# A graph network's attention layers: softmax weights in two batches of chunks instead of three, with their pieces spread over the ticks

## The diff under test

The three batches of 32, 32 and 36 rows become two of 64 and 36. A piece is put into a tick only if the tick before has none. TensorE does its part of a piece a tick after the others. The plan's clock takes the slowest of three engines for each tick, and adds 2.5 us to a tick with nothing in it. The reciprocal of the softmax sum is taken after the transposes, from PSUM, over 128 partitions and two columns for each row, where it was taken over the batch's rows and 256 columns, and the two products move there with it.

```diff
-BATCHES = ((0, 32), (32, 64), (64, ROWP))
-READY = 96, 190, 290
-NODE_TIME = 2.6, 2.6, 3.4
-SUM_TIME = 2.6, 2.6, 5.0
+FIRST2 = (L - 1) * DG
+BATCHES = ((0, 64), (64, ROWP))
+READY = 172, 256
 HELD = 240
...
+def tick_time(layer, node, slots, piece):
+
+    late, last = node is not None and node >= FIRST2, layer == L - 1
+    pe = 2.2 * (node is not None) + 2.2 * slots
+    dve = (3.5 if late else 0.95) * (node is not None) + (5.6 if last else 3.35) * slots + 2.5 * piece
+    act = (3.3 if late else 1.65) * (node is not None) + (5.1 if last else 3.5) * slots
+    return max(pe, dve, act)
...
             w = None
-            if own and len(plan) > first + 1:
-                w = own.pop(0)
-            elif not own and pieces and at - begun >= READY[pieces[0][1]]:
-                w = pieces.pop(0)
+            if len(plan) > first + 1 and plan[-1][2] is None:
+                if own:
+                    w = own.pop(0)
+                elif pieces and at - begun >= READY[pieces[0][1]]:
+                    w = pieces.pop(0)
...
-            kind = min(L - 1, (m or 0) // DG)
-            at += NODE_TIME[kind] * (m is not None) + SUM_TIME[layer] * (i is not None)
-            if m is None and i is None and w is None:
-                plan.pop()
-                at = max(at + 1.0, begun + (READY[pieces[0][1]] if pieces else HELD))
+            at += tick_time(layer, m, i is not None, w is not None) or 2.5
...
-    return plan
+    return plan + [(None, None, None)]
...
                         if b > 0:
-                            nc.tensor.transpose(p_w[0:1, 400:400 + nr], bwd[rows, 0:1], idr)
-                        for n in range(2):
+                            nc.tensor.transpose(p_w[0:1, 400:400 + nr], fwd[rows, 0:1], idr)
+                        for n, x in enumerate((ex[rows, 0], ex[rows, 1], fwd[rows])):
                             for j in range(2):
-                                t = nc.tensor.transpose(p_w[:, (2 * n + j) * ROWP:(2 * n + j) * ROWP + nr], ex[rows, n, j * 128:(j + 1) * 128], idr)
+                                t = nc.tensor.transpose(p_w[:, (2 * n + j) * 64:(2 * n + j) * 64 + nr], x[:, j * 128:(j + 1) * 128], idr)
...
+                before = None
                 for n, a, w in plan:
...
-                    if w is not None:
-                        if w[1] is None:
-                            own_weights(w[0], w[2])
+                    if before is not None:
+                        if before[1] is None:
+                            own_weights(before[0], before[2])
                         else:
-                            weights(*w)
+                            weights(*before)
+                    before = w
...
-                        after(nc.vector.tensor_scalar(fwd[rows], fwd[rows], 1e-30, None, ALU.max))
-                        after(nc.vector.reciprocal(bwd[rows], fwd[rows]))
-                        after(nc.vector.tensor_tensor(ex[rows, 0], ex[rows, 0], bwd[rows], ALU.mult))
-                        nc.vector.tensor_tensor(ex[rows, 1], ex[rows, 1], bwd[rows], ALU.mult).then_inc(dve_k, 1)
+                        nc.vector.tensor_scalar(fwd[rows], fwd[rows], 1e-30, None, ALU.max).then_inc(dve_k, 1)
                     if part == 7:
                         dve.wait_ge(pe_k, turned + 6)
+                        turn = lambda n: p_w[:, 128 * n:128 * (n + 1)].rearrange("q (j p) -> q j p", j=2)[:, :, 0:nr]
+                        share = own[:, 0:2 * nr].rearrange("q (j p) -> q j p", j=2)
+                        after(nc.vector.reciprocal(share, turn(2)))
                         for n, x in enumerate((self.w_edge, self.w_self)):
-                            after(nc.vector.tensor_copy(x[:, 2 * r0:2 * r1].rearrange("q (p j) -> q j p", j=2),
-                                                        p_w[:, 2 * n * ROWP:2 * (n + 1) * ROWP].rearrange("q (j p) -> q j p", j=2)[:, :, 0:nr]))
+                            after(nc.vector.tensor_tensor(x[:, 2 * r0:2 * r1].rearrange("q (p j) -> q j p", j=2), turn(n), share, ALU.mult))
                         if b > 0:
-                            nc.vector.tensor_tensor(fac[:], runs[:, r0:r0 + 1], p_w[0:1, 400:401], ALU.mult).then_inc(fac_in, 1)
+                            after(nc.vector.reciprocal(gap[:], p_w[0:1, 400:401]))
+                            nc.vector.tensor_tensor(fac[:], runs[:, r0:r0 + 1], gap[:], ALU.mult).then_inc(fac_in, 1)
+                            dve.wait_ge(fac_in, nb)
```

More of the change, by code:

```diff
@@ L1971, in phase_gats @@
             NB = len(BATCHES) - 1
-            FIRST2 = (L - 1) * DG
             SLOT2 = (L - 1) * AG
```

## The computation

```python
def layer(h_in, p):
    Wl, asl, adl, Wel, ael, bl, gl, bel = p
    h = h_in @ Wl
    a = (h @ asl)[src_f] + (h @ adl)[dst_f] + ea_f @ (Wel @ ael)
    a = jnp.where(a > 0, a, 0.2 * a)
    m = jax.ops.segment_max(a, dst_f, num_segments=n)
    ea = jnp.exp(a - m[dst_f])
    denom = jax.ops.segment_sum(ea, dst_f, num_segments=n)
    alpha = ea / denom[dst_f]
    out = jax.ops.segment_sum(h[src_f] * alpha[:, None], dst_f, num_segments=n) + bl
    mu = jnp.mean(out, axis=-1, keepdims=True)
    var = jnp.var(out, axis=-1, keepdims=True)
    out = (out - mu) * jax.lax.rsqrt(var + 1e-05) * gl + bel
```

## The kernel as it stood

| | before |
|---|---|
| time, median of 3 (us) | 3405.74 (3401.31 to 3407.77) |
| the profiled execution's own time (us) | 3423.43 |
| its span (us) | 3421.6 |
| granted TensorE clock, mean of the span | 0.857 |
| busy TensorE matmul / VectorE / ScalarE / GpSimd | 84% / 78% / 65% / 57% |
| busy in 2050 to 2100 us: TensorE / VectorE / ScalarE (us of 50) | 49.59 / 45.34 / 45.42 |
| busy in 3200 to 3250 us: TensorE / VectorE / ScalarE (us of 50) | 38.86 / 48.36 / 37.20 |

### Profiler output for the unedited kernel

The page is one execution under the profiler, slowest core; times in us unless marked ns, Lnnn a source line. Parts: engine busy times, 40 slices in busy tenths (PEclk is TensorE's granted clock), DMA queues, the critical chain, the costliest instruction groups (busy, mean ns, idle before and its releaser), DMA issues. The chain is left out here.

```text
span 3421.6 us, 67455 instructions
## 1 busy us (share of the span) xinstructions
PE 2871.7 (84%) x18081; PEld 2345.7 (69%) x18081; DVE 2653.9 (78%) x8166; ACT 2241.1 (65%) x5893; POOL 1941.8 (57%) x1994
## 2 busy tenths in 40 slices
PE   4889999969979997887566799999999898787786
PEld 3667777745545554454566798999999888777685
DVE  4889999966547876998577458866587888889996
ACT  2778888832224555887366567767587776777785
POOL 6767774026757765762777477203773004774676
PEclk8999999968889998999688899989898677877555
DMA  6996677647754553654677688868887667886453
GB/s 206 396 337 222 226 229 252 226 129 197 207 158 121 153 150 107 189 175 160 178 233 227 202 264 286 260 182 260 264 292 232 196 206 223 256 266 191 126 169 107
DMA packets 419338, 723.50 MB, mean 211 GB/s; under 512 B 76431, under 2 KB 137908, under 8 KB 418606
## 3 DMA queue, kind: packets, MB, share of 16 engines
q1 hardware_dynamic: 350990, 610.53, 54.1%
q0 software_dynamic: 63040, 107.35, 12.9%
q10 hardware_dynamic: 5024, 2.30, 0.3%
HBM read 428.65 MB, written 321.10 MB: 219 GB/s over the span
## 5 line engine op out<-in xcount | busy, mean ns | idle before, releaser
L683 POOL DMA_INDIRECT msgs<-t_gat,row_i x591 | 571.5, 967 | 655.1 <-DMA t_gat<-t_hn 437.3
L1738 PEld LDWEIGHTS t_p_q<-mean_col,t_nsq 128*128 128x128 f32 x2352 | 336.5, 220 | 29.9 <-issue 29.8
L2246 ACT ACTIVATE t_nnt<-t_p_nt,cxt 128x512 f32<-128x512 f32 x294 | 200.4, 682 | 227.3 <-PE t_p_nt L2083 227.0
L1738 PE MATMUL t_p_q<-mean_col,t_nsq 128*128 128x1 f32 x2352 | 325.8, 260 | 23.7 <-ACT t_asd L2281 18.2
L699 POOL DMA_INDIRECT dg_g_ring<-t_xw,src_i x197 | 191.8, 974 | 253.8 <-DVE slot_id L1202 201.7
L675 POOL DMA_INDIRECT gc_ring<-t_x,row_i x197 | 192.4, 977 | 117.0 <-issue 59.7
L675 POOL DMA_INDIRECT rg_ring<-t_x,row_i x197 | 197.3, 1001 | 107.3 <-issue 52.2
L2006 POOL DMA_INDIRECT out_rows<-t_hn,own_i x197 | 197.2, 1001 | 106.7 <-issue 81.1
L2083 PE MATMUL t_p_nt<-ident,t_nh 128*128 128x128 f32 x1176 | 213.7, 312 | 45.4 <-ACT t_nsq L2247 34.4
L1731 PE MATMUL t_p_nh<-wx,t_nnt 128*128 128x132 f32 x1568 | 245.3, 304 | 1.9 <-DVE t_hn L1752 1.1
L675 POOL DMA_INDIRECT g_ring<-t_h,row_i x197 | 194.2, 986 | 87.8 <-issue 58.8
(11 more groups left out here) (410 smaller groups left out, 8159.9 us busy)
## 6 DMA issues: line engine op xcount, KB each, us to landing
t_gat<-t_hn SPq DMA_DIRECT2D x296, 264.0 KB
t_nh<-t_gat SPq DMA_DIRECT2D x294, 264.0 KB
t_x<-de_x SPq DMA_DIRECT2D x196, 256.0 KB
t_ah<-t_gat SPq DMA_DIRECT2D x150, 264.0 KB
t_gat<-de_h SPq DMA_DIRECT2D x98, 264.0 KB
t_xw<-in_x_map SPq DMA_DIRECT2D x28, 903.0 KB
de_xt<-in_x_t SPq DMA_DIRECT2D x98, 256.0 KB
t_xn<-t_x SPq DMA_DIRECT2D x98, 256.0 KB
```

Source lines behind the costliest of these rows:

```text
L683: self.nc.gpsimd.indirect_dma_start(out=self.msgs[:, c, 0:width], out_offset=None, in_=table, in_offset=bass.IndirectOffsetOnAxis(ap=idx[: ...
L1738: last = self.nc.tensor.matmul(p_q[:, j:j + 1], sq[:, j * D:(j + 1) * D], self.mean_col[:], start=True, stop=True)
L2246: nc.scalar.activation(nnt[:, g % 2], p_nt[:], ACT.Identity, bias=bias).then_inc(act_nt, 1)
```

## Forecast, written ahead of the run

Plain node and slot items were taken as bound by TensorE, third-layer items by VectorE. The layers summed to 1560 us against 1482, 78 slower, plus 12 for stalls: 3495 us, slower, range 3440 to 3550.

## On the chip

The kernel now needs 3.7% more time.

The changed kernel takes 3532.56 us (median of 9 runs, 3524.0 to 3553.2), the kernel before 3408.04 us in the same comparison (10 runs, 3398.9 to 3418.48): a ratio of 1.0367, 95% interval 1.0345 to 1.039, slower by 124.5 us.

What follows compares the result with a forecast made beforehand.

Steps and rivals of the forecast that it cites:

- 145 ticks in the first layer: Plan count after the change: 91 ticks before the first slot item, 145 in a layer, 281 node items in two layers, 19 left.
- the layers at 464, 611 and 485 us: Three attention layers after the change: together 1560 us against 1482 before, 78 slower.
- The second layer: 51 plain nodes 115 us, 85 late nodes 289, 50 slots 162, pieces and stalls 45: 611 us.
- the prediction's prices of 3.4 and 2.25 us an item: Time per item: about 3.4 us for a late (third-layer) node item, 2.25 us for a plain one bound by TensorE.
- idle for about 90 us under the third gather: Third layer: with only 19 node items left, VectorE idles for about 90 us while GpSimd gathers.
- The first layer: 195 items at 2.25 us, 439, plus 25 of stalls: 464 us, against about 448 before.
- The third: Third layer: second batch's gather until 250 us with 8 slots done, 42 at 5.1, 214, pieces and end 21: 485 us.
- The 12 us that the prediction added for stalls: Added to the layers' sum: 12 us for stalls on the second batch's pieces among slots.
- the savings: Already in the layers' sum: three batches of about 14 us of VectorE, and most of the reciprocal's 1.75 us each.
- The strongest way to the other side: TensorE loses waits on pieces, 60 to 80 us in each of two layers; order costs less: 3370 us. Chance faster 0.08.

## Afterwards

### Why the prediction was right

The main cause is the order of the plan. The new rules (a slot item waits for 64 rows of weights, and a piece comes at most every second tick) let 145 node items pass in the first layer where 114 did, and 281 by the end of the second where 228 did. The 53 third-layer items that moved from the third layer into the second had kept the engines busy while GpSimd gathers the third layer's rows; without them VectorE stood still for 107.3 us under that gather and for 37.8 us at its end. With the node items stopped in each layer where they stopped before (114 and 227), and all else of the change kept, the kernel took 3428.39 us against 3532.56, a ratio to the kernel before of 1.003 (1.0004 to 1.0057) in place of 1.0367 (1.0345 to 1.039). The kernel before with only this order forced on it, its pieces made ready later but otherwise as they were, was slower by 4.66% (ratio 1.0466, 1.0437 to 1.0495). Over eight kernels the time falls with the node items left for the third layer: 17 left, 1.0466; 19, 1.0367; 42 to 47, 1.0123 to 1.0195; 72 or 73, 1 to 1.0069.

Point by point:

- The prediction counted 145 ticks in the first layer, 281 node items in two layers and 19 left. The plan has just these (and 72 left before, where 74 were counted), and the trace agrees: third-layer node work runs from 2502.9 to 3046.1 us, before from 2662.2 to 3149.5.
- It put the layers at 464, 611 and 485 us against 448, 495 and 539: 16 and 116 us longer and 54 shorter, 78 in all. Counted from the first gather the traces give 478, 608 and 501 us against 438, 495 and 542: 39 and 113 longer and 41 shorter, 111 in all. The second layer, the largest term, is right to 3 us.
- The second layer's 113 us more are nearly all in the items exchanged. It has 53 third-layer items more and 31 plain ones fewer: by the prediction's prices of 3.4 and 2.25 us an item, 53 times 3.4 less 31 times 2.25 is 110.
- It said that VectorE would idle for about 90 us under the third gather. VectorE waited 107.3 us for the first batch and 37.8 us more for a buffer that GpSimd frees only after its last gather, a wait that the prediction did not name; the whole layer's VectorE idle time rose from 42 us (543 less 501) to 174 (501 less 327).
- Two terms were mis-sized. The first layer grew by 39 us where 16 were forecast: the layer before had taken 438 us and not 448, and the changed one took 478 and not 464. The third took 501 us and not 485: the rows of its second batch came after 254 us where 250 were forecast, but only six slot items were through by then where eight were counted, and from there to the last slot row it took 248 us where 235 were counted. The two come to 36 us; the predicted 3495 us lay 38 under the median, inside the stated range. The 12 us that the prediction added for stalls are offset by the 14 us by which the profiled execution lies under its median.
- The prediction counted the savings as real, and they are: VectorE has some 50 us less work in the three layers, and in the first layer a matmul record takes 121 ns of the layer's time (475.4 us over 3939) where it took 131 (436.4 over 3336), at a granted clock of 0.96 where it was 0.90. But they did not show in the time. With the order of before put back VectorE still had 48 us less work (1127.6 against 1175.3), and the layers took 456, 491 and 547 us against 438, 495 and 542. There the first slot transposes came at 2130.2 us, against 2044.9 before, and TensorE still waited 14.4 us for a batch's rows in the third layer; how much each of these took was not tried apart.
- The strongest way to the other side was that TensorE loses its waits on pieces, put at 60 to 80 us in each of the first two layers, and that the order costs less than counted. The first half held in kind and not in size: in the trace before TensorE waits 18 and 19 us there on pieces, after it none and 4. The order cost no less than counted.

The Trainium skill says in "Perfetto Trace Analysis", section "Optimization Strategy", that a kernel with several regimes, each with another most-contended engine, may gain from interleaving them. This case's traces agree, from the losing side: before, the third layer's node items (VectorE) ran under a gather (GpSimd), and VectorE was busy for 92% of that layer; with most of them taken away it is busy for 65%, and they cost their full price in the layer before.

### What to carry to other kernels

Where engines walk one list in order, ask of every change to it which work is left to run under the next long wait, and count that before the cost of the instructions that change. A plan that fills each tick with the next item in line is greedy: delaying one kind of item moves the other kind forward, and the bill comes a stage later. Here one limit on how far node items may run ahead took the loss from 3.67% to 0.3%, while 48 us less work on VectorE, at the old order, brought no gain in time. It also pays to ask what else the long wait holds: here the buffers of the finished rows, which GpSimd frees only after its gathers.

### What the runs showed of the hardware

With the order of before put back, the mean granted clock was 0.864 to 0.879 in ten executions, against 0.855 to 0.862 in thirteen of the kernel before, and the kernel took 0.3% longer. In the changed kernel's first layer the clock was 0.96, where it had been 0.90: TensorE ran node items there nearly without gaps, in stretches wholly at 2.4 GHz (1.00 from 1950 to 2100 us), and the layer, with 31 more of them, still took 39 us longer. In the changed kernel's third layer the clock stood at 0.50 (1.2 GHz) from the 110.7 us hole on, and it did so before too, with no such hole, from 3200 us on, in the run of slot items in which VectorE is busy for over 48 of 50 us. A higher clock is no sign of a better plan.

In these two kernels the time of VectorE's reciprocal goes with the columns, not with the partitions:

```profile
L2558 DVE RECIPROCAL t_bwd<-t_fwd x9: 1741/1742/1751, 2028.6 to 3210.6; 32x256 f32<-32x256 f32 x6, 36x256 f32<-36x256 f32 x3
```

```profile
L2568 DVE RECIPROCAL t_own<-t_p_w x6: 594/772/958, 2118.6 to 3332.7; 128x128 f32<-128x128 f32 x3, 128x72 f32<-128x72 f32 x3
```

256 columns on 32 or 36 partitions take 1742 ns, 128 columns on 128 partitions 958 and 72 columns 594, so 6.1 to 6.5 ns for each further column, where a product of 256 columns (L2559 of the kernel before) takes 415 ns in all. The two shorter ones read from PSUM and the long one does not; what that does was not tried apart. The reciprocals of the changed kernel cost VectorE about 11 us less in all (15.7 us in nine against 4.6 in six, of two batches in place of three); no gain in time from it was measured.
